# A top-nine softmax mask as the difference of two sets of exponentials, and a new order of work on five engines

## The diff under test

The mask is formed in another way. ScalarE computes the exponentials of all lags from PSUM into `E_all` in SBUF, and the exponentials of `left2` (the lags without the nine, where NEG gives zero) into `E_rest`, with the same bias. GpSimd subtracts the second from the first: W is what is left. The matrix products that write the correlation banks anew wait for ScalarE (`a_E`) and no longer for VectorE's product. Several steps change places in the queues of TensorE, ScalarE, VectorE and GpSimd.

```diff
+        E_all, E_rest = (sb(n, [128, NT, L]) for n in ("E_all", "E_rest"))
...
             def correlation(s):
                 wait(pe, g_QK, 2 * (s + 1))
-                wait(pe, v_W, s)
+                wait(pe, a_E, s)
...
# TensorE, one slot
                 if there(l):
                     low(l)
+                if there(g):
+                    transposed_W(g)
                 if there(f):
                     ffn_half(f)
                 if there(s):
                     spectrum(s)
-                if there(g):
-                    transposed_W(g)
                 if there(h):
                     inverse(h)
+                if there(g):
+                    spectrum_of_W(g)
                 if there(n):
...
                     context(n, "UR", t_UR)
-                if there(g):
-                    spectrum_of_W(g)
                 if there(h):
                     transposed_x(h)
+                if there(s):
+                    correlation(s)
                 if there(n):
...
                     context(n, "UI", t_UI)
-                if there(s):
-                    correlation(s)
...
# ScalarE, one slot (etop now ahead of the copy WT; xT ahead of deviation and mean)
+                if there(c):
+                    wait(act, v_shift, c + 1)
+                    wait(act, v_left2, NT * (c + 1))
+                    wait(act, g_W, c)
+                    for k in range(NT):
+                        last = act.activation(E_rest[:, k, :], left2[:, k, :], ACT.Exp, bias=shift[c % 2][:, k:k + 1])
+                    last.then_inc(a_Erest, 1)
...
                     wait(act, v_shift, c + 1)
+                    wait(act, g_W, c)
                     for k in range(NT):
-                        last = act.activation(corr[k], corr[k], ACT.Exp, bias=shift[c % 2][:, k:k + 1])
+                        last = act.activation(E_all[:, k, :], corr[k], ACT.Exp, bias=shift[c % 2][:, k:k + 1])
                     last.then_inc(a_E, 1)
...
# GpSimd, one slot (rs2l moved here from the slot's end)
+                if e % 2 == 1 and there(e):
+                    wait(pool, v_lrec, e // 2 + 1)
+                    pool.tensor_tensor(rs2l[e // 2 % 2][:, :], rs2[:, :], lrec[:, :], ALU.mult).then_inc(g_rs2l, 1)
+                if there(c):
+                    wait(pool, a_E, c + 1)
+                    wait(pool, a_Erest, c + 1)
+                    wait(pool, g_SA, 2 * c)
+                    pool.tensor_tensor(W[:, :, :], E_all[:, :, :], E_rest[:, :, :], ALU.subtract).then_inc(g_W, 1)
                     for p, op in enumerate((ALU.add, ALU.subtract)):
-                        wait(pool, v_W, c + 1)
+                        wait(pool, g_W, c + 1)
...
# VectorE, one slot: stop and shift follow left2 at once; then with_K(0), lraw, nlmax, with_K(1)
+                    wait(dve, a_Erest, c)
                     for t in range(NT):
                         dve.match_replace(left2[:, t, :], ninth[:, t, :], left1[:, t, :], NEG).then_inc(v_left2, 1)
...
-                    wait(dve, v_left2, NT * (c + 1))
-                    wait(dve, g_SA, 2 * c)
-                    wait(dve, a_E, c + 1)
-                    dve.scalar_tensor_tensor(W[:, :, :].rearrange("p (b t) l -> p b t l", b=2),
-                                             left2[:, :, :].rearrange("p (b t) l -> p b t l", b=2), NEG,
-                                             pC01[:, :, 0:2, :], ALU.is_equal, ALU.mult).then_inc(v_W, 1)
```

More of the change, by code:

```diff
@@ L162, in build @@
         a_WT, a_XT, a_le, a_zT, a_F = (sem("a_" + n) for n in "WT XT le zT F".split())
+        a_Erest, g_W = sem("a_Erest"), sem("g_W")
         v_P, v_PW = ([sem(f"v_{n}{p}") for p in "RI"] for n in ("P", "PW"))
         v_init, v_B, v_ABT, v_parts, v_moments = (sem("v_" + n) for n in "init B ABT parts moments".split())
-        v_top, v_nmax, v_left1, v_nine, v_dtop, v_left2, v_stop, v_shift, v_W = (
-            sem("v_" + n) for n in "top nmax left1 nine dtop left2 stop shift W".split())
+        v_top, v_nmax, v_left1, v_nine, v_dtop, v_left2, v_stop, v_shift = (
+            sem("v_" + n) for n in "top nmax left1 nine dtop left2 stop shift".split())
         v_x2, v_lraw, v_lmax, v_lrec, v_z, v_out = (
@@ L484, in _ @@
                 n, c, g, h, e, y, f = s + 1, s - 1, s - 2, s - 3, s - 4, s - 5, s - 6
+                if s == 2:
+                    weights_A()
                 if y % 2 == 1 and there(y):
@@ L489, in _ @@
                     act.copy(zT[:, :], pZ).then_inc(a_zT, 1)
-                if s == 2:
-                    weights_A()
                 if there(f) and f // 2 < BY_POOL:
@@ L497, in _ @@
                     act.activation(ffn[:, cols[f % 2]], pO[:, :], ACT.Copy, scale=rs2l[f // 2 % 2][:, :]).then_inc(a_F, 1)
+                if there(c):
+                    wait(act, v_dtop, c + 1)
+                    act.activation(etop[:, :, :], dtop[:, :, :], ACT.Exp).then_inc(a_etop, 1)
                 if there(g):
@@ L502, in _ @@
                 if there(c):
-                    wait(act, v_dtop, c + 1)
-                    act.activation(etop[:, :, :], dtop[:, :, :], ACT.Exp).then_inc(a_etop, 1)
-                if there(c):
                     wait(act, v_stop, c + 1)
                     act.activation(lnsum[:, :], stop[:, :], ACT.Ln).then_inc(a_ln, 1)
+                if there(c):
[5 more added lines that the diff above has]
+                    last.then_inc(a_Erest, 1)
                 if e % 2 == 1 and there(e):
@@ L524, in _ @@
                     act.copy(UR[n % RING], pU[:, :]).then_inc(a_UR, 1)
+                if there(h):
+                    wait(act, t_XT, h + 1)
+                    act.copy(xT[h % 2][:, :], pO[:, :]).then_inc(a_XT, 1)
                 if s % 2 == 0 and s > 0 and there(s + 2):
@@ L528, in _ @@
                     mean(s // 2 + 2)
-                if there(h):
-                    wait(act, t_XT, h + 1)
-                    act.copy(xT[h % 2][:, :], pO[:, :]).then_inc(a_XT, 1)
                 if there(n):
@@ L536, in _ @@
                     act.copy(UI[n % RING], pU[:, :]).then_inc(a_UI, 1)
-                if there(n):
-                    normalised(n)
                 if s == 4:
@@ L541, in _ @@
                     weights_B(1)
+                if there(n):
+                    normalised(n)
                 if h % 2 == 1 and there(h):
@@ L616, in _ @@
                     both(0, g)
-                if e % 2 == 1 and there(e):
-                    wait(pool, v_lrec, e // 2 + 1)
-                    pool.tensor_tensor(rs2l[e // 2 % 2][:, :], rs2[:, :], lrec[:, :], ALU.mult).then_inc(g_rs2l, 1)
         @block.vector
@@ L692, in _ @@
                                              x2[f // 2 % 3][:, cols[f % 2]], ALU.mult, ALU.add).then_inc(v_out, 1)
+                if there(c):
+                    wait(dve, v_nine, c + 1)
+                    wait(dve, a_Erest, c)
+                    for t in range(NT):
+                        dve.match_replace(left2[:, t, :], ninth[:, t, :], left1[:, t, :], NEG).then_inc(v_left2, 1)
                 if s in (-1, 0):
@@ L698, in _ @@
                 if there(c):
-                    wait(dve, v_nine, c + 1)
-                    for t in range(NT):
-                        dve.match_replace(left2[:, t, :], ninth[:, t, :], left1[:, t, :], NEG).then_inc(v_left2, 1)
+                    wait(dve, a_etop, c + 1)
+                    dve.reduce_sum(stop[:, :], etop[:, :, :], AX.X).then_inc(v_stop, 1)
+                if there(c):
+                    wait(dve, a_ln, c + 1)
+                    dve.tensor_tensor(shift[c % 2][:, :], nmax, lnsum[:, :], ALU.subtract).then_inc(v_shift, 1)
+                if there(s):
+                    with_K(0, s)
                 if ffn_here:
@@ L708, in _ @@
                                              ALU.mult, ALU.add).then_inc(v_lraw, 1)
-                if there(c):
-                    wait(dve, a_etop, c + 1)
-                    dve.reduce_sum(stop[:, :], etop[:, :, :], AX.X).then_inc(v_stop, 1)
                 if ffn_here:
@@ L718, in _ @@
                     with_K(1, s)
[L719 to L724, removed]
                 if there(h):
```

## The program it belongs to

```python
# q = layernorm(x); k = v = ctx; eight heads of 128 columns, L = 128
corr = ifft(fft(q) * conj(fft(k))).real          # along the positions
w, idx = top_k(corr, 9)                           # 9 lags of each column
w = softmax(w)
for i in range(9):                                # rows past the end repeat the last one
    out += w[i] * v[minimum(idx[i] + pos, L - 1)]
x = x + out
# router scores = H * softmax(layernorm(x) @ Wr.T + br)
x = x + 2 * einsum("bshr,hor,bsh->bso", layernorm(x) @ A, B, scores)
```

## The kernel as it stood

| | |
|---|---|
| time, median of 3 runs | 370.82 us (368.62 to 370.94) |
| time of the profiled execution | 367.21 us |
| span of the profiled execution | 365.4 us |
| TensorE matmuls (PE) busy | 333.6 us, 91% |
| VectorE (DVE) busy | 307.3 us, 84% |
| GpSimd (POOL) busy | 235.7 us, 64% |
| ScalarE (ACT) busy | 219.4 us, 60% |

### Profiler output for the unedited kernel

The page is one execution under the profiler, slowest core; times in us unless marked ns, Lnnn a source line. Parts: engine busy times, 40 slices in busy tenths (PEclk is TensorE's granted clock), DMA queues, the critical chain, the costliest instruction groups (busy, mean ns, idle before and its releaser), DMA issues.

```text
span 365.4 us, 6587 instructions
## 1 busy us (share of the span) xinstructions
PE 333.6 (91%) x1788; PEld 174.8 (48%) x1788; DVE 307.3 (84%) x1103; ACT 219.4 (60%) x521; POOL 235.7 (64%) x336
## 2 busy tenths in 40 slices
PE   5467899899999999999999999999999999997872
PEld 2134355555555554555455555555554555454330
DVE  1155499899999999999999999999999999999733
ACT  2305535867676776767676767676776766562420
POOL 0023245758869686868686977868686868676530
PEclk9956799999999999999999999999999999999999
DMA  5763133333335353535353543435243313132002
GB/s 179 233 202 101 65 96 102 103 102 102 77 74 152 88 148 101 161 94 152 102 159 103 134 125 82 136 97 149 87 148 103 102 38 94 46 102 86 29 30 87
DMA packets 23557, 39.93 MB, mean 109 GB/s; under 512 B 3128, under 2 KB 16568, under 8 KB 23520
## 3 DMA queue, kind: packets, MB, share of 16 engines
q1 hardware_dynamic: 23520, 39.50, 37.4%
HBM read 18.52 MB, written 8.39 MB: 74 GB/s over the span
## 4 chain that ended last, share of the span: by engine, by line
POOL 45%; issue 28%; PE 16%; DVE 5%; ACT 3%; DMA 2%; SPq 1%; POOLq 0%; DVEq 0%; ACTq 0%
POOL RI L575 17%; POOL X L554 8%; POOL SA L602 6%; POOL QKI L596 5%; PE pO L340 3%; POOL rs L588 2%; PE pC L316 2%; PE pU L355 2%; POOL rs L568 2%; PE pO L390 2%; PE pL L379 2%; DMA X<-in_x 1%; PE pW L350 1%; PE pW L294 1%; POOL nm L609 1%
## 5 line engine op out<-in xcount | busy, mean ns | idle before, releaser
L575 POOL TENSOR_TENSOR RI<-PW 128x512 f32<-128x512 f32 x64 | 80.8, 1276 | 3.1 <-DVE PW L656 3.1
L596 POOL TENSOR_TENSOR QKR<-P 128x256 f32<-128x256 f32 x32 | 23.3, 727 | 90.9 <-DVE P L665 90.9
L355 PE MATMUL pU<-CTX,M_sb 128*128 128x512 f32 x128 | 67.3, 608 | 5.3 <-ACT U L524 4.5
L340 PE MATMUL pO<-RI,M_sb 128*128 128x512 f32 x128 | 60.5, 595 | 4.5 <-issue 2.7
L602 POOL TENSOR_TENSOR SA<-W 128x256 f32<-128x256 f32 x64 | 45.4, 730 | 5.2 <-DVE W L745 4.5
L665 DVE TENSOR_TENSOR P<-pQ,KQ 128x512 f32<-128x512 f32 x64 | 43.1, 682 | 0.3 <-issue 0.3
L519 ACT ACTIVATE pC<-pC,shift 128x128 f32<-128x128 f32 x128 | 35.6, 341 | 12.1 <-DVE shift L722 12.1
L656 DVE TENSOR_TENSOR PW<-pW,U 128x1024 f32<-128x1024 f32 x32 | 39.1, 1223 | 1.9 <-PE pW L350 0.2
L501 ACT COPY WT<-pU 128x512 f32<-128x512 f32 x32 | 18.8, 586 | 33.6 <-PE pU L325 33.6
L658 DVE TENSOR_TENSOR PW<-pW,U 128x1024 f32<-128x1024 f32 x32 | 38.8, 1214 | 0.0
L379 PE MATMUL pL<-ABT,xT 128*128 128x136 f32 x256 | 36.7, 286 | 1.9 <-ACT xT L532 1.9
(11 more groups left out here) (89 smaller groups left out, 631.8 us busy)
## 6 DMA issues: line engine op xcount, KB each, us to landing
X<-in_x SPq DMA_DIRECT2D x16, 512.0 KB, 4.4
KQ<-U SPq DMA_DIRECT2D x64, 128.0 KB, 2.4
CTX<-in_ctx SPq DMA_DIRECT2D x15, 512.0 KB, 3.7
out<-X SPq DMA_DIRECT2D x13, 512.0 KB, 5.0
KQ<-U SPq DMA_DIRECT2D x64, 64.0 KB, 2.0
out<-X SPq DMA_DIRECT2D x6, 256.0 KB, 2.2
CTX<-in_ctx SPq DMA_DIRECT2D x2, 256.0 KB, 4.3
PW<-in_L_ffn_A SPq DMA_DIRECT2D x1, 512.0 KB
```

The lines of the kernel that those rows point to most:

```text
L340: last = mm(pO[:, :], M[k], RI[p][:, :], start=(p == 0), stop=(p == 1))
L355: mm(pU[:, :], M[k], CTX[n // 2 % CTXS][:, cols[n % 2]], start=True, stop=True).then_inc(done, 1)
L575: pool.tensor_tensor(RI[p][:, :], PW[:, 2 * p, :], PW[:, 2 * p + 1, :], (ALU.add, ALU.subtract)[p]).then_inc(g_RI, 1)
L596: pool.tensor_tensor(QK[p][:, :], P[:, 2 * p, :], P[:, 2 * p + 1, :], op).then_inc(g_QK, 1)
```

## A guess before measuring

The prediction took TensorE, busy 100.00 of 100 us, as the bound. It added 0 in the steady part and 1 to 2 us for fill and drain, giving 372 us, range 365 to 381.

## Timing with the edit

New time over old: 1.0193, so slower.

The changed kernel takes 377.32 us (median of 4 runs, 374.26 to 378.61) against 369.74 us before (4 runs, 368.62 to 370.94). The ratio is 1.0193, with a 95% interval of 1.0115 to 1.0270: slower by 1.9%. The profiled execution of after took 376.58 us with a span of 374.8 us, 9.4 us more than the span of before; the medians lie 7.6 us apart, as the profiled execution of before (367.21 us) was faster than its four timed runs.

A forecast was written before the change was run, and what follows sets the result against it.

The forecast's parts named there:

- no change as the likeliest case: Whole kernel: time within 1% of before, chance 0.46; faster by over 1% 0.2, slower by over 1% 0.34.
- GpSimd falling behind: GpSimd, two waits a group, lags 0.4 us, holding TensorE's transposes: 32 x 0.4 = 13 us, 384 us; slower by over 1%: 0.34.
- TensorE sets the pace: Steady stretch, 160 to 260 us: TensorE is busy 100.00 of 100 us at full granted clock and bounds the kernel.
- VectorE would stand for the logarithm and gain nearly nothing: VectorE loses 677 ns a group but stands about 0.25 us for hand-over, 0.21 for logarithm, perhaps 0.2 back.
- GpSimd and ScalarE would take the added work: Per group: GpSimd's added 1.28 us fits its idle time; ScalarE gets at most 1.4 us, reaching some 85% busy.
- TensorE keeps every matmul and only takes them in another order, so 9.8 us a group stays: TensorE's steady part: same matmuls reordered, each of 32 groups still 9.8 us, so the change adds 0.
- Fill and drain cost 1 to 2 us: Pipeline's fill and drain: 1 to 2 us more, as the mask's path through two exponential sets and GpSimd is longer.

## Looking back

### Why the prediction held in its range and missed in its sum

The prediction said 372 us, 365 to 381, no change as the likeliest case; the kernel takes 377.3 us against 369.7, 1.9% more. That the time lies in the range is partly luck: the one way to a slower kernel that was forecast was GpSimd falling behind, and the loss came from TensorE's order, which the sum put at nothing.

**TensorE sets the pace: right.** It was busy for 100.00 of 100 us before and for 99.72 after. VectorE lost its masked product, 6.8 us of busy time in 100, and nothing became faster.

**VectorE would stand for the logarithm and gain nearly nothing: right, with a size off.** The forecast was 0.25 us for the hand-over, 0.21 for the logarithm and perhaps 0.2 back, some 0.66 us a group. It stands 0.38 us: the 0.25 was ScalarE's own idle time before the logarithm, not the cost of a hand-over. In every second slot it also stands 0.46 us for the exponentials of the nine.

**GpSimd and ScalarE would take the added work: right.** The subtraction on GpSimd takes 1.28 us as forecast. GpSimd comes to 88% and ScalarE to 79% of the steady stretch (85% was forecast), and TensorE waits for GpSimd in no steady slot. The rival in which GpSimd holds up TensorE and the time is 384 us did not come.

**"TensorE keeps every matmul and only takes them in another order, so 9.8 us a group stays": this step failed, and it is the main cause.** Two groups take 20.18 us instead of 19.59, 7.3 us over 25 slots of the 9.4 us between the two profiled executions. With the mask of before and TensorE's new order alone, two groups also take 20.18 us, so the order does it and not the mask's arithmetic. A slot is the pipeline's step for one group, marked by VectorE's first operation on it (`max`). The loss has two parts:

- In every second slot TensorE stands 0.31 us for zT, the transposed low-rank activations, which ScalarE copies from PSUM. The new order makes UI, a product for the context's spectrum, the last large one of TensorE's slot, 1.1 us later than before, while the low-rank product that needs zT moved only by the 0.47 us of the transposes of W. ScalarE's queue has the copy of UI and the normalisation of q ahead of zT. With nothing changed but the copy of zT put ahead of q, two groups take 19.84 us instead of 20.18, and the 25 slots 248.2 us instead of 251.8.
- The other 0.25 us of two groups are the cost of the borders between TensorE's steps: the same ten steps, none of which names a wait, take 9.88 us a slot in the new order and 9.76 in the old, from start to start. They take the same times with either mask. With the early zT, the spectrum of W put back behind UR (the other product for the context's spectrum) gives 19.75 us for two groups, and the transposes of W put back as well 19.70.

What makes a border dear is not settled. The Trainium skill, TensorEngine Tiling (Array Packing), section Tiling Modes, states that a change of tiling mode drains TensorE. Steps with tiles of 64 rows or columns alternate with full ones in both orders, with six changes a slot in each, so by that rule alone the orders would cost the same; the trace shows 0.12 us a slot between them. Beside the inverse the change of tile does go with the cost: the inverse, of full tiles, takes 1.72 us between two full-tile steps, 1.82 with the spectrum of q (64 columns) ahead of it, and 1.91 with the spectrum of W (64 rows) behind it as well. UR does not follow this: it takes 0.95 to 0.96 us, whether the step behind it has full tiles (the transposes of x) or 64 rows (the spectrum of W).

**Fill and drain cost 1 to 2 us: about the sum (-0.7 + 2.8), but not the reason given.** The fill is the time up to the `max` of group 6, the drain the time from the `max` of group 31 on. The longer path through two sets of exponentials did not lengthen the fill, since the correlation moved ahead of UI: in two kernels with the new mask that differ in this move alone the fill took 88.7 us with it and 93.1 without. In the drain, 1.9 us come from the low-rank product, which now stands behind the transposes of W, and these wait for SA. TensorE's timeline of after:

```profile
349.03 0.66 PE L327 MATMUL pU<-M_sb,SA 128*128 128x128 f32 x4 [1.17 <-POOL SA L621]
349.52 1.02 PE L392 MATMUL pO<-BT,zT 128*128 128x512 f32 x2
```

That product starts 11.0 us after the last `max`, before the change 9.2; with the old mask in the new order 11.2, and with the new mask in the old order 9.2: the order again. The remaining 0.95 us is the last product of the kernel, which took 2.05 us instead of 1.10, with a granted clock of 0.54 of full from 369 to 373 us, most of it at the lower of its two levels, 1.2 GHz; before, it ran at 1.00, the upper level, 2.4 GHz.

**What the order buys.** With the new mask and TensorE's order of before the kernel took 379.0 us (1.0252 of the time before), no less than with the new order. There ScalarE's copy of UR stands behind 2.4 us of exponentials, UI on TensorE waits for it, two groups take 19.91 us, and the fill grows from 87.4 to 92.9 us. So the new mask and the new order each cost time alone (1.0252 and 1.0275 of the time before), and together not the sum (1.0193): the correlation ahead of UI covers ScalarE's longer work and brings in the late zT. None of the five arrangements with the new mask that were tried besides came below 375 us. Taking work off VectorE bought nothing, as TensorE was full.

The Trainium skill, Trainium Kernel Development and Optimization, section Performance Expectations, calls matmul busy time a bad metric for how close a kernel is to its roofline, since matmuls are pipelined, and the busy share of weight loads, beside MFU, a good one. The trace agrees on the first: 100.00 and 99.72 us in 100 while a group takes 3% longer. On the second it differs: the weight loads went up, from 52.12 to 52.75 us in 100, as the kernel became slower. The count of instructions in the stretch, 552 to 543, and the distance between two `max` operations show the loss.

### What to carry to other kernels

On an engine that is full, the order of its steps is part of the cost: measure the distance from start to start of its steps before and after, since the busy share can stay as it is; here it was 100.00 and 99.72 us in 100. When a product moves to the end of a slot, follow what hangs on it through the other engine's in-order queue; here a copy of 0.26 us, queued behind steps of 0.59 and 0.82 us, held the full engine 0.31 us in every second slot. Before moving work off an engine, ask whether the full engine gets anything from it.

### What the runs showed of the hardware

The exponentials read from SBUF took longer than those read from PSUM, both written to SBUF: 390 against 355 ns for 128x128.

After a stand of the same length TensorE's granted clock fell in one execution and not in another. In the changed kernel the transposes of W in the drain waited 1.17 us. With ScalarE's copy of zT put ahead of q they waited 1.17 us too, and behind it the clock was lower. TensorE's timeline of the latter, and its stretch from 344 to 349 us (length, busy us and count of PE, PEld, DVE, ACT and POOL, granted clock, DMA share, GB/s):

```profile
345.25 1.12 PE L327 MATMUL pU<-M_sb,SA 128*128 128x128 f32 x4 [1.17 <-POOL SA L621]
346.16 1.91 PE L392 MATMUL pO<-BT,zT 128*128 128x512 f32 x2
```

```profile
344.00:349.00 5.00, 2.94 (x8) 1.32 (x7) 0.88 (x3) 1.71 (x3) 4.64 (x7) 0.66 0.00 0
```

The same low-rank product (the second line) took 1.91 us here and 1.02 us in the changed kernel, at a mean clock of 0.66 of full over this stretch, part of it at the lower of the two levels (1.2 GHz); from 345 to 350 us of the changed kernel the clock was 1.00, the upper one (2.4 GHz). The transposes ahead of it took 1.12 us against 0.66, and the last product but one 1.41 against 1.12, where the clock read 0.85 from 365 to 366 us. Together this is the 1.6 us by which that drain is longer, and why a gain of 3.6 us over the 25 slots showed as 2.2 us of the span.
